# Context product of a linear-attention layer by 64x64 blocks on array quarters, with three moves in TensorE's order

## The edit

The context product M is made in two groups of two pairs. Each group issues four matmuls of 64 rows by 64 columns of stationary data, one for each head, without the zero blocks, each on a quarter of its own: both upper-row heads into one bank, both lower-row heads into the other. The heads stand in another order in M, so the rows of W_out are put into that order on the host, and the query bias is taken in eight products of 64 columns for four of 128. Both tiles of a group are announced at its end. The value tiles V are issued in two halves, with the transposes of the maxima between the halves of the second tile and their rows between the halves of the fourth. Contexts 0 to 2 stand after value tile 5 and 3 to 7 after value tile 7; VectorE shifts keys 4 to 7 ahead of its value tiles 4 and 5. The output projection's last early chunk of tile 0 stands one duo earlier, and that of tile 1 in duo 15 and no longer behind the last scores.

```diff
-EARLY_H = {14: [(0, (0, 1))], 15: [(0, (2,)), (1, (0, 1))]}
+EARLY_H = {14: [(0, (0, 1, 2))], 15: [(1, (0, 1, 2))]}
...
+WO_HEADS = (0, 2, 3, 1, 4, 6, 7, 5)
...
-            def context_matrix(p):
-
-                bank = main_bank(("M", p))
+            def context_matrices(g):
+
+                upper, lower = slice(0, HD), slice(HD, P)
+                first, second = 2 * g, 2 * g + 1
+                banks = [main_bank(("M", p)) for p in (first, second)]
                 pe.wait_ge(ctx_done, 1)
                 pe.wait_ge(wq_centred, CH)
-                pe.matmul(bank, ctx_sb[:, p, :], wq[:, p, :], start=True, stop=True).then_inc(made["M"], 1)
+                for rows, p, to in ((upper, first, upper), (lower, first, lower), (upper, second, lower), (lower, second, upper)):
+                    bank = banks[0 if rows is upper else 1]
+                    mm = pe.matmul(bank[to], ctx_sb[rows, p, rows], wq[rows, p, :], start=True, stop=True)
+                mm.then_inc(made["M"], 2)
 
             def query_bias():
 
                 for p in range(PAIRS):
-                    mm = pe.matmul(vec_ps[:, 0, p:p + 1], ctx_sb[:, p, :], bias1[:, BQ1, p:p + 1], start=True, stop=True)
+                    for h in range(2):
+                        to = HD * (p % 2 if h == 0 else 1 - p % 2)
+                        chunk = p // 2 * 2 + h
+                        mm = pe.matmul(vec_ps[to:to + HD, 0, chunk:chunk + 1], ctx_sb[:, p, HD * h:HD * (h + 1)], bias1[:, BQ1, p:p + 1],
+                                       start=True, stop=True)
                 mm.then_inc(mb_made, 1)
...
             early = range(CH - 1)
-            projection(1, [2])
             projection(2, early)
...
             for n in range(SC):
-                tokens_product("V", n, WHOLE)
-                if n == 0:
+                tokens_product("V", n, FIRST)
+                if n == 1:
 
                     pe.wait_ge(max_taken, SC - 1)
                     for d in range(CH):
                         mm = pe.transpose(kmax_ps[:, d * P:(d + 1) * P], k_max_run[:, d * P:(d + 1) * P], cst[:, IDENT, :])
                     mm.then_inc(max_turned, 1)
-                elif n == 2:
+                elif n == 3:
 
                     pe.wait_ge(k_diag_ready, 1)
                     rows_of_diagonal(kmax_ps).then_inc(k_max_rows, 1)
-                for m in {4: [0], 5: [1, 2], 6: [3, 4], 7: [5, 6, 7]}.get(n, []):
+                tokens_product("V", n, SECOND)
+                for m in {5: [0, 1, 2], 7: [3, 4, 5, 6, 7]}.get(n, []):
                     context(m)
             ffn_matrix(0)
             ffn_matrix(1)
-            for p in range(PAIRS):
-                context_matrix(p)
+            for g in range(PAIRS // 2):
+                context_matrices(g)
             query_bias()
...
             shift_keys(3)
+            for n in range(4, SC):
+                shift_keys(n)
             vals(4)
-            shift_keys(4)
-            shift_keys(5)
             vals(5)
-            shift_keys(6)
-            shift_keys(7)
...
-        "w_out": chunked(a["L1_attn_W_out"].T),
+        "w_out": chunked(a["L1_attn_W_out"].T.reshape(HEADS, HD, C)[list(WO_HEADS)].reshape(C, C)),
```

## What the kernel has to compute

```python
# layer 0: x (8, 512, 32, 32) -> xf (8, 512, 1024)
xn = group_norm(xf, gn_w, gn_b)
qkv = w_qkv @ xn + b_qkv
weight = softmax(q.T k / sqrt(64)); a = v @ weight.T
x = xf + (w_proj @ a + b_proj)
# layer 1: t = tokens (1024 x 512) of x
q, k, v = split(ln(t) @ W_qkv.T + b_qkv)
k = softmax(k, over tokens)
context = einsum('bhtd,bhtv->bhdv', k, v)      # 64 x 64 for each head
out = einsum('bhtd,bhdv->bhtv', q, context)
t = t + out @ W_out.T + b_out
t = t + (ln(t) @ dequant_nf4(qidx, scales).T) @ W.T
```

## Baseline

| what | value |
|---|---|
| time, median of 3 runs | 363.21 us |
| profiled execution, its own time | 362.68 us |
| its span (slowest core) | 360.8 us |
| TensorE matmul busy | 344.1 us (95%) |
| VectorE busy | 267.2 us (74%) |
| ScalarE busy | 176.5 us (49%) |
| GpSimd busy | 170.0 us (47%) |
| TensorE in the chain that ended last | 68% |
| VectorE, ScalarE and GpSimd in that chain | 10%, 6% and 4% |
| granted TensorE clock, mean of the profiled core | 1.0 |

### Profiler output for the unedited kernel

One profiled execution on the slowest core, in us unless ns is written; L12 is line 12 of the kernel. 1 busy time (PEld: TensorE's weight loads), 2 busy tenths in 40 slices (PEclk: granted clock), 3 DMA queues, 4 the chain that ended last, 5 costly groups with the idle time before them and its releaser, 6 DMA issues.

```text
span 360.8 us, 5212 instructions; the slowest of 8 cores (359.6 to 360.8 us)
## 1 busy us (share of the span) xinstructions
PE 344.1 (95%) x1762; PEld 233.5 (65%) x1762; DVE 267.2 (74%) x409; ACT 176.5 (49%) x423; POOL 170.0 (47%) x296
## 2 busy tenths in 40 slices
PE   0999999999999999999999999999899999999996
PEld 0976666575455555555344477788787778878775
DVE  2777666677798877777987499779975375489886
ACT  1677555544687668666766835503352431124210
POOL 0024244664776667686444424859550500057450
PEclk9999999999999999999999999999999999999999
DMA  6957000000006000000710032000020000000033
GB/s 185 261 197 236 1 2 0 1 2 0 2 1 233 3 0 1 3 0 3 232 58 3 2 123 112 0 0 0 2 94 25 2 1 0 2 0 0 2 116 116
DMA packets 5209, 18.18 MB, mean 50 GB/s; under 512 B 960, under 2 KB 1472, under 8 KB 4288
## 3 DMA queue, kind: packets, MB, share of 16 engines
q1 hardware_dynamic: 5184, 17.86, 15.3%
HBM read 15.76 MB, written 2.10 MB: 49 GB/s over the span
## 4 chain that ended last, share of the span: by engine, by line
PE 68%; DVE 10%; issue 7%; ACT 6%; POOL 4%; DMA 2%; SPq 1%; DVEq 0%; ACTq 0%; POOLq 0%
PE fill L411 14%; PE pv_ps L411 12%; PE scores L468 12%; PE scores L411 11%; PE pv_ps L481 8%; PE fill L481 8%; POOL total L1573 3%; DMA raw_qk<-in_w_qk 2%; DVE neg_max L1015 2%; ACT probs L860 2%; DVE centred_t L1200 1%; DVE ke L1232 1%; ACT xn L821 1%; PE pv_ps L643 1%; ACT centred_t L903 1%
## 5 line engine op out<-in xcount | busy, mean ns | idle before, releaser
L860 ACT ACTIVATE probs<-scores,neg_max 128x512 f32<-128x512 f32 x128 | 86.2, 686 | 55.2 <-DVE neg_max L1015 55.0
L1015 DVE TENSOR_REDUCE neg_max<-scores 128x2 f32<-128x1024 f32 x64 | 76.4, 1216 | 25.7 <-PE scores L468 25.7
L468 PE MATMUL scores<-qq,kk 64*128 64x512 f32 x384 | 54.2, 410 | 1.8 <-ACT probs L860 1.7
L468 PEld LDWEIGHTS scores<-qq,kk 64*128 64x128 f32 x384 | 33.3, 184 | 27.6 <-issue 13.2
L411 PE MATMUL pv_ps<-xn,wqk 128*128 128x512 f32 x120 | 31.3, 396 | 0.0
L481 PE MATMUL pv_ps<-probs,vs 128*64 128x512 f32 x128 | 30.1, 601 | 0.8 <-POOL vs L1506 0.7
L481 PE MATMUL fill<-probs,vs 128*64 128x512 f32 x128 | 29.8, 600 | 0.1
L1480 POOL TENSOR_TENSOR max_shift<-joint_max,neg_max 128x4 f32<-128x4 f32 x32 | 10.3, 323 | 37.9 <-DVE joint_max L1022 37.9
L1573 POOL TENSOR_TENSOR total<-tok 128x512 f32<-128x512 f32 x4 | 6.9, 1720 | 41.7 <-DVE tok L1378 28.8
L411 PEld LDWEIGHTS pv_ps<-xn,wqk 128*128 128x128 f32 x120 | 22.2, 188 | 6.7 <-issue 2.2
L860 ACT ACTIVATION_READ_ACCUMULATOR probs<-scores,neg_max 128x1 f32 x128 | 25.9, 202 | 0.0
(11 more groups left out here) (194 smaller groups left out, 651.1 us busy)
## 6 DMA issues: line engine op xcount, KB each, us to landing
x_in<-in_x SPq DMA_DIRECT2D x4, 512.0 KB, 7.7
raw_qk<-in_w_qk SPq DMA_DIRECT2D x4, 512.0 KB, 17.3
wkv_raw<-in_w_kv SPq DMA_DIRECT2D x1, 2048.0 KB, 9.2
x_res<-in_x SPq DMA_DIRECT2D x4, 512.0 KB, 6.5
out<-tok SPq DMA_DIRECT2D x7, 256.0 KB, 2.4
raw_v<-in_w_v SPq DMA_DIRECT2D x1, 1024.0 KB, 12.6
raw_p<-in_w_proj SPq DMA_DIRECT2D x1, 1024.0 KB, 7.1
nf_q<-in_qidx SPq DMA_DIRECT2D x1, 1024.0 KB, 9.4
```

Of the source, the lines that this page charges most:

```text
L468: mm = pe.matmul(s_ps[half][:, cols(h)], kk[rows, pair % 2, a, s * P:(s + 1) * P], qq[rows, pair % 2, m, cols(half)], start=(n == 0), stop ...
L860: nc.scalar.activation(probs[at][:, h, cols(half)], s_ps[half][:, cols(h)], ACT.Exp, bias=neg_max[:, at, half, h:h + 1], accum_out=row_sum ...
L1015: nc.vector.tensor_reduce(neg_max[:, k % DEEP, half, :], s_ps[half][:, :].rearrange("p (h n) -> p h n", h=2), AX_X, ALU.max, negate=True). ...
```

## Timing with the edit

The kernel now needs 0.95% less time.

The kernel after takes 359.88 us (median of 6 executions), the kernel before 363.11 in the same set; the ratio is 0.9905, with an interval of 0.9891 to 0.9919. That is 3.4 us faster (2.9 to 4.0). The spans of the profiled executions went from 360.8 to 357.7 us.

What follows compares the result with a forecast made beforehand. TensorE was taken to bound the second layer: 0.9 (maxima) + 0.5 (context groups) - 0.2 (new wait) + 0.9 (context product) + 0.3 (early pieces) = 2.4 us off 363.2, predicting 360.8 us, range 359.8 to 362.2.

Steps and rivals of the forecast that it cites:

- TensorE bounds the second layer, and what leaves its queue comes off the end: Second layer from the value tiles on: TensorE hardly idles, other engines follow, and removed work shortens the kernel nearly one for one.
- The wait for the maxima: Value stage: transposes of the maxima waited 0.91 us for VectorE; half a tile later this is covered, 0.9 us off.
- Contexts in fewer groups: Value stage: beginning a group costs some 0.2 us; two context groups for four save about 0.5 us with the shape changes.
- a new wait of 0.2: End of value stage: value tile 7 can't leave before context 3 has run, so the last context may wait about 0.2 us.
- The context product: Context product M: four quarters run at once, but the second group waits for both WF tiles; 0.9 us off, not 1.7.
- The strongest way to the other side: Context product: blocks don't overlap in quarters, each group takes about 3.4 us, stage grows 3.4 us, kernel ends at 365.1 us.
- The query bias: Query bias behind the context product: its time stays about equal.
- The early output pieces: Early projection pieces fill 0.51 us idle ahead of the scores and leave the stretch behind the last scores; maybe 0.3 us.

## Afterwards

### Why the direction was right and the gain came out larger

The main cause of the measured gain is that TensorE, which sets the time of the stage of the value tiles and contexts, got through it 1.90 us sooner (28.93 to 27.03 us): 1.14 us by the transposes of the maxima half a tile further down, and 0.76 by two groups of contexts for four. The context product and the query bias gave 1.04 us net, the early output pieces 0.17 to 0.19. The kernel went from 363.1 to 359.9 us (ratio 0.9905, 0.9891 to 0.9919), where 2.4 us less had been forecast.

**TensorE bounds the second layer, and what leaves its queue comes off the end: right.** The changed stretches of TensorE's timeline shortened by 3.13 us together, and the last group of Y starts 3.09 us earlier. With only the context product and the query bias put back as before, the value stage kept its whole gain and the kernel was 2.1 us faster than before (1.3 to 3.0).

**The wait for the maxima, forecast at 0.9 us: right in mechanism, sized too small.** With this move alone the stage shortened by 1.14 us. The idle time was 0.91. Value tile 0, behind which TensorE ran empty, took 2.88 us up to the idle time, where twelve matmuls in an unbroken stream take 2.72; that is 0.16 us more, and the transposes themselves cost about 0.06 us less (0.35 for 0.41 from start to start). The work that waits for them on VectorE was not delayed: it begins its reduction at 258.85 us before and 258.70 after, since VectorE is busy with the feed-forward weights until then.

**Contexts in fewer groups, forecast at 0.5 us less a new wait of 0.2: this is the step that failed.** It gave 0.76 us alone. The forecast counted what it costs to begin a group, about 0.2 us, and little for going back to the wide products. A group costs about 0.38 us in all: with two groups fewer the stage was 0.76 us shorter, with two more 0.76 longer, with the same 128 context instructions and 96 product instructions in each. The timeline shows where it lies. Some 0.15 us lie inside the group, where sixteen instructions at 0.03 us make 0.47 and 0.62 is taken (274.04 to 274.66, in the run with six groups). The other 0.23 us lie around it: half a value tile of six matmuls takes 1.36 us from start to start inside a stream (half of 2.72) and, with a context behind it and one ahead, 1.59 (272.45 to 274.04). Of these, 0.09 us come ahead of a group (value tile 4 in the kernel before, 265.25 to 268.06, takes 2.81). That much goes with the change of tile size: the first two WF tiles take 5.67 us ahead of a context product on 64x64 quarters and 5.58 ahead of one of 128x128, both in float32 with 512 columns. The 0.14 us behind a group need no such change: in the kernel before, the two WF tiles behind the query bias take 5.59 us (291.06 to 296.65), where 24 matmuls in a stream take 5.44 (296.65 to 302.09), though that bias is made with 128x128 tiles of one column. The Trainium skill, TensorEngine Tiling (Array Packing), Key Properties, says that changing the tiling mode drains TensorE; the 0.09 us agree with it. What the rest of the 0.38 us comes from, the short instructions, their weight loads or their type, no run here separates.

The new wait of 0.2 us didn't come: behind value tile 7, context 3 has been made by about 277.4 us, VectorE empties tile 7 from 277.54 to 278.29, and contexts 3 to 6 keep TensorE at work until then: their 64 instructions of about 0.03 us last from 276.74 to about 278.7.

**The context product, forecast at 0.9 us less: right within 0.1 us, and for the reason given.** It became 0.88 us shorter, and the WF tiles ahead of it 0.09 longer, so 0.79 net. Eight instructions of 64x64 took 1.02 us from start to start (286.42 to 287.44). A full-array instruction of the same 512 columns takes 1.72 / 4 = 0.43 us, so one after another they would have taken 3.4 us, and two at a time 1.7: all four quarters worked at once. The page TensorEngine Tiling (Array Packing) of the Trainium skill, Key Properties, says that different tiles can execute matmuls in parallel, and the trace agrees. The stage didn't halve, because its second group needs the bank of the second WF tile: TensorE sat idle for 0.44 us until VectorE had emptied it at 285.63 + 0.69 = 286.32 us. The same page, PSUM Bottleneck, warns that copies out of PSUM may become the limit when tiling has made TensorE faster; the trace agrees as far as this one wait, for a tile that full-array products had made. The strongest way to the other side, quarters that don't overlap, is ruled out by the same numbers.

**The query bias, forecast as equal: wrong by 0.25 us.** Sixteen instructions of 64 columns of stationary data take 0.56 us where eight of 128 took 0.81, and the two WF tiles behind them take the same (5.58 for 5.59 us). Whether the two column halves of the array worked at once, or a weight load of half the size counts, is not shown.

**The early output pieces, forecast at 0.3 us: the mechanism was right, the size 0.17 alone and 0.19 in the change.** The longer piece fills the 0.51 us of idle time ahead of the scores in duo 14 (the last but one pair of units in the first layer), and the values of duo 15 start at the same moment as before (200.92 for 200.89 us). But 0.68 us of matmuls taken out behind the last scores meets the last attention output, whose low part VectorE makes only after it has split the key and value weights; TensorE now waits for it for 0.26 us, and the stream that it breaks costs a little more.

The sum of 2.4 us was therefore short by about 0.7 against the timeline: 0.7 in the value stage and 0.25 in the bias, less 0.1 each in the early pieces and around the context product. By the times the kernel gained 3.4 us (2.9 to 4.0). The range of 359.8 to 362.2 us missed at its lower end, by 0.04 us, which is less than the runs can tell apart. It had been laid around terms read from idle times and instruction times, and left too little room for what a break in the stream costs around the idle time.

### What to carry to other kernels

When an engine is the bound, price a small piece of work in its stream from start to start over its neighbours too, not by its own duration: here each group of context matmuls between wide ones cost about 0.38 us beside its instructions, so gathering small pieces of one shape into fewer groups was worth nearly as much as the new context product. A wait on such an engine can often be covered by putting its consumer half a tile later, if the engine that the result goes to is busy anyway. A block-diagonal product of 64x64 blocks gained here from array quarters, with the two row halves writing to different banks; look then at which bank the next group needs, since a group that takes two banks at once waits for the later of the two, 0.44 us here.

### What was not expected of the hardware

- A group of short, narrow matmuls in this stream of wide ones has a fixed price: with six, four and two groups of the same context work the stage took 29.69, 28.93 and 28.17 us, 0.38 us for each group, on a straight line.
- Ahead of a float32 product on 64x64 quarters the same two WF tiles took 5.67 us, ahead of the same product in 128x128 tiles 5.58: a change of tile size alone cost 0.09 us.
- Four float32 matmuls on quarters, eight instructions in all, took 1.02 us, against 0.86 for one full-array float32 matmul of the same columns. What the other 0.16 us go to is not shown.
- A product of one column is not priced by its columns: sixteen instructions of 64 columns of stationary data took 0.56 us, eight of 128 took 0.81.
